# A Mamba-2 style mixer: the inter-chunk and state products change from one float32 matmul to three float32r matmuls on split operands

### Which function is being tuned?

```python
proj = jnp.einsum('bld,pd->blp', hidden_states, in_proj_w)
...
xBC = jax.nn.silu(conv)              # causal convolution over 4 tokens
...
def step(state, inp):
    dA_t, dtx_t, B_t, C_t = inp
    state = state * dA_t[..., None, None] + dtx_t[..., None] * B_t[:, :, None, :]
    y_t = jnp.einsum('bhpn,bhn->bhp', state, C_t)
    return (state, y_t)
...
yn = (yg * lax.rsqrt(var + EPS)).reshape(B, L, I) * norm_weight
yn = yn * jax.nn.silu(gate)
out = jnp.einsum('bli,di->bld', yn, out_proj_w)
```

### What does the change do?

Each operand of the inter-chunk and of the state product is split into a high part (a ScalarE copy to float32r) and a low part (a GpSimd subtraction), and the float32 matmul becomes three float32r matmuls that accumulate in the same bank. New on ScalarE for a chunk: `c_hi` and `st_hi` (chunks 2 to 7), `b_hi` and `dec_hi` (chunks 0 to 5). New on GpSimd: `c_lo` and `st_lo`, ahead of the norm of the chunk before, and `b_lo` and `dec_lo`, behind the decayed dtx. TensorE now waits for `inter_lo` and `dec_low`.

```diff
--- before.py
+++ after.py
@@ -161,11 +161,15 @@
         bc = sb("bc", [P, P])
         b_tok = sb("b_tok", [P, P])
 
+        b_hi, b_lo = sb("b_hi", [P, P], F32R), sb("b_lo", [P, P], F32R)
+        dec_hi, dec_lo = sb("dec_hi", [P, GC], F32R), sb("dec_lo", [P, GC], F32R)
         dtx = sb("dtx", [P, 2, GC])
         dtx_dec = sb("dtx_dec", [P, GC])
         dx = sb("dx", [P, GC])
         state = sb("state", [P, SEQS, GC])
 
+        c_hi, c_lo = sb("c_hi", [P, P], F32R), sb("c_lo", [P, P], F32R)
+        st_hi, st_lo = sb("st_hi", [P, GC], F32R), sb("st_lo", [P, GC], F32R)
         y = sb("y", [P, GC])
         ssq = sb("ssq", [P, 2])
         var_eps = sb("nvar", [P, 2])
@@ -229,6 +233,8 @@
         inter_step, y_done, state_step, state_done = sem("inter_step"), sem("y_done"), sem("state_step"), sem("state_done")
         squared, nvar_done, rstd_done, yn_done = sem("squared"), sem("nvar_done"), sem("nrstd_done"), sem("yn_done")
         gated = sem("gated")
+        inter_hi, inter_lo = sem("inter_hi"), sem("inter_lo")
+        dec_high, dec_low = sem("dec_high"), sem("dec_low")
         stored = [sem("stored0"), sem("stored1")]
         x_ahead = sem("x_ahead")
         params_loaded, masks, params_done, a_exp = sem("params_loaded"), sem("masks"), sem("params_done"), sem("a_exp")
@@ -341,9 +347,24 @@
             def decayed(g, k):
 
                 pool.wait_ge(dtx_done, NT * g + k + 1)
-                need(pool, multiplied, NT * g + k)
+                need(pool, dec_low, MOVES * g + k)
                 pool.tensor_tensor(heads(dtx_dec[:, :]), heads(dtx[:, k % 2, :]),
                                    per_head(mix.decay, k, g), ALU.mult).then_inc(dec_done, 1)
+
+            def decayed_low(g, k):
+                pool.wait_ge(b_copied, MOVES * g + k + 1)
+                pool.tensor_tensor(b_lo[:, :], b_tok[:, :], b_hi[:, :].bitcast(F32), ALU.subtract)
+                pool.wait_ge(dec_high, MOVES * g + k + 1)
+                pool.tensor_tensor(dec_lo[:, :], dtx_dec[:, :], dec_hi[:, :].bitcast(F32),
+                                   ALU.subtract).then_inc(dec_low, 1)
+
+            def inter_low(g, k):
+
+                pool.wait_ge(inter_hi, (NT - SEQS) * g + k - SEQS + 1)
+                toks = slice(chunk_tile(k) * P, (chunk_tile(k) + 1) * P)
+                pool.tensor_tensor(c_lo[:, :], xbc[:, XT + 1, toks], c_hi[:, :].bitcast(F32), ALU.subtract)
+                pool.tensor_tensor(st_lo[:, :], state[:, k % 2, :], st_hi[:, :].bitcast(F32),
+                                   ALU.subtract).then_inc(inter_lo, 1)
 
             def norm(g, k):
 
@@ -414,10 +435,13 @@
                         norm(before, mult)
                     if START <= s:
                         k = s - START
+                        if k >= SEQS:
+                            inter_low(g, k)
                         if k:
                             norm(g, k - 1)
                         if k < MOVES:
                             decayed(g, k)
+                            decayed_low(g, k)
 
             pool.memset(eps[:, :], NORM_EPS).then_inc(constants, 1)
             if first_half:
@@ -489,13 +513,28 @@
             def b_tokens(g, k):
                 act.wait_ge(bc_done, NT * g + k + 1)
                 need(act, multiplied, NT * g + k)
-                act.activation(b_tok[:, :], bank_bg[:, 0:P], ACT.Copy).then_inc(b_copied, 1)
+                need(act, dec_low, MOVES * g + k)
+                act.activation(b_tok[:, :], bank_bg[:, 0:P], ACT.Copy)
+                act.activation(b_hi[:, :], bank_bg[:, 0:P], ACT.Copy).then_inc(b_copied, 1)
+
+            def decayed_high(g, k):
+                act.wait_ge(dec_done, MOVES * g + k + 1)
+                need(act, multiplied, NT * g + k)
+                act.activation(dec_hi[:, :], dtx_dec[:, :], ACT.Copy).then_inc(dec_high, 1)
 
             def square(g, k):
                 act.wait_ge(y_done, NT * g + k + 1)
                 need(act, y_turned, NT * (g - 1) + k + 1)
                 act.activation(yn[:, k, :], y[:, :], ACT.Square, scale=GC ** -0.5,
                                accum_out=ssq[:, k % 2:k % 2 + 1]).then_inc(squared, 1)
+
+            def inter_high(g, k):
+
+                act.wait_ge(multiplied, NT * g + k)
+                act.wait_ge(state_done, MOVES * g + k - SEQS + 1)
+                toks = slice(chunk_tile(k) * P, (chunk_tile(k) + 1) * P)
+                act.activation(c_hi[:, :], xbc[:, XT + 1, toks], ACT.Copy)
+                act.activation(st_hi[:, :], state[:, k % 2, :], ACT.Copy).then_inc(inter_hi, 1)
 
             def scale_y(g, k):
                 act.wait_ge(rstd_done, NT * g + k + 1)
@@ -582,12 +621,16 @@
                         split_next_hi(g, s, last)
                         if k < NT - 2:
                             load_cum(g, k + 2)
+                        if k >= SEQS:
+                            inter_high(g, k)
                         if k:
                             square(g, k - 1)
                         if k < MOVES:
                             b_tokens(g, k)
                         if k:
                             scale_y(g, k - 1)
+                        if k < MOVES:
+                            decayed_high(g, k)
 
             for t in range(NT):
                 high(2 * t)
@@ -896,7 +939,6 @@
 
             def mult(g, k):
                 t = chunk_tile(k)
-                toks = slice(t * P, (t + 1) * P)
                 pe.wait_ge(attn_done, NT * g + k + 1)
                 pe.wait_ge(dtx_done, NT * g + k + 1)
                 need(pe, y_done, NT * g + k)
@@ -905,12 +947,15 @@
                     mm = pe.matmul(bank_y[:, h * HD:(h + 1) * HD], attn[:, k % 2, h, :],
                                    dtx[:, k % 2, h * HD:(h + 1) * HD], start=True, stop=True)
                 if k >= SEQS:
-                    pe.wait_ge(state_done, MOVES * g + k - SEQS + 1)
-                    mm = pe.matmul(bank_inter[:, :], xbc[:, XT + 1, toks], state[:, k % 2, :], start=True, stop=True)
+                    pe.wait_ge(inter_lo, (NT - SEQS) * g + k - SEQS + 1)
+                    pe.matmul(bank_inter[:, :], c_hi[:, :], st_hi[:, :], start=True, stop=False)
+                    pe.matmul(bank_inter[:, :], c_hi[:, :], st_lo[:, :], start=False, stop=False)
+                    mm = pe.matmul(bank_inter[:, :], c_lo[:, :], st_hi[:, :], start=False, stop=True)
                 if k < MOVES:
-                    pe.wait_ge(b_copied, MOVES * g + k + 1)
-                    pe.wait_ge(dec_done, MOVES * g + k + 1)
-                    mm = pe.matmul(bank_state[:, :], b_tok[:, :], dtx_dec[:, :], start=True, stop=True)
+                    pe.wait_ge(dec_low, MOVES * g + k + 1)
+                    pe.matmul(bank_state[:, :], b_hi[:, :], dec_hi[:, :], start=True, stop=False)
+                    pe.matmul(bank_state[:, :], b_hi[:, :], dec_lo[:, :], start=False, stop=False)
+                    mm = pe.matmul(bank_state[:, :], b_lo[:, :], dec_hi[:, :], start=False, stop=True)
                 mm.then_inc(multiplied, 1)
 
             def turn(g, k, drain=False):
```

### What did one profiled run look like?

One profiled execution on the slowest core, in us unless ns is written; L12 is line 12 of the kernel. 1 busy time (PEld: TensorE's weight loads), 2 busy tenths in 40 slices (PEclk: granted clock), 3 DMA queues, 4 the chain that ended last, 5 costly groups with the idle time before them and its releaser, 6 DMA issues. The chain is left out here.

```text
span 3166.9 us, 46751 instructions
## 1 busy us (share of the span) xinstructions
PE 3087.4 (97%) x15048; PEld 2533.2 (80%) x15048; DVE 2423.1 (77%) x4252; ACT 1183.5 (37%) x1890; POOL 469.4 (15%) x515
## 2 busy tenths in 40 slices
PE   7999999999999997999999999999997999999998
PEld 6888888888888886888888888888885888888776
DVE  7777786877787787887877778687876888677877
ACT  3433343434333343433333434343333223244433
POOL 3311020201011121420111102020111000001112
PEclk9999999999999998999999999999998999999999
DMA  3322222232322214313222222223222444456654
GB/s 129 118 80 87 81 67 87 67 99 64 102 74 79 87 61 128 123 61 103 72 86 83 76 86 67 86 70 96 68 85 93 143 143 145 141 193 216 212 198 173
DMA packets 168068, 335.13 MB, mean 106 GB/s; under 512 B 14193, under 2 KB 84977, under 8 KB 167921
## 3 DMA queue, kind: packets, MB, share of 16 engines
q1 hardware_dynamic: 140880, 246.95, 24.8%
q10 hardware_dynamic: 22944, 71.84, 6.6%
q0 software_dynamic: 4096, 14.68, 1.2%
HBM read 288.85 MB, written 44.56 MB: 105 GB/s over the span
## 5 line engine op out<-in xcount | busy, mean ns | idle before, releaser
L876 PE MATMUL bank<-x_hi,w_hi 128*128 128x512 f32 x2560 | 1025.8, 401 | 0.5 <-DVE acc L637 0.5
L878 PE MATMUL bank<-x_hi,w_lo 128*128 128x512 f32 x2560 | 1001.5, 391 | 0.0
L877 PE MATMUL bank<-x_lo,w_hi 128*128 128x512 f32 x2560 | 997.2, 390 | 0.0
L637 DVE SCALAR_TENSOR_TENSOR acc<-bank,conv_w,acc 128x511 f32<-128x511 f32 (+2 forms) x576 | 431.0, 748 | 334.7 <-ACT acc L453 307.9
L878 PEld LDWEIGHTS bank<-x_hi,w_lo 128*128 128x128 f32 x2560 | 480.4, 188 | 105.0
L877 PEld LDWEIGHTS bank<-x_lo,w_hi 128*128 128x128 f32 x2560 | 481.9, 188 | 93.6
L876 PEld LDWEIGHTS bank<-x_hi,w_hi 128*128 128x128 f32 x2560 | 481.4, 188 | 92.7 <-issue 1.3
L1383 PE MATMUL bank<-wo_hi,y_hi 128*128 128x512 f32 x1024 | 402.7, 393 | 26.6 <-DVE wo_lo L1250 23.3
L1384 PE MATMUL bank<-wo_lo,y_hi 128*128 128x512 f32 x1024 | 400.6, 391 | 0.0
L1385 PE MATMUL bank<-wo_hi,y_lo 128*128 128x512 f32 x1024 | 400.4, 391 | 0.0
L453 ACT ACTIVATE acc<-bank,tap_par 128x512 f32<-128x512 f32 x192 | 149.3, 777 | 616.2 <-PE bank L878 594.2
(11 more groups left out here) (164 smaller groups left out, 3617.4 us busy)
## 6 DMA issues: line engine op xcount, KB each, us to landing
w_raw<-in_w_in SPq DMA_DIRECT2D x160, 512.0 KB, 3.6
cum_b<-cum_scratch ACTq DMA_DIRECT2D x128, 512.0 KB, 3.8
y_raw<-y_scratch SPq DMA_DIRECT2D x128, 512.0 KB, 3.4
y_scratch<-gate SPq DMA_DIRECT2D x128, 256.0 KB, 2.4
wo_raw<-in_w_out SPq DMA_DIRECT2D x128, 256.0 KB, 3.5
xbc<-in_x SPq DMA_DIRECT2D x16, 512.0 KB, 3.7
yn<-in_x SPq DMA_DIRECT2D x16, 512.0 KB, 3.7
o_sb<-in_x POOLq DMA_DIRECT2D x16, 512.0 KB, 6.1
```

Source lines behind the costliest of these rows:

```text
L637: dve.scalar_tensor_tensor(acc[:, s % 2, back:], bank_proj[s % 2][:, 0:SEQ - back], mix.conv_w[:, g, m, 3 - back:4 - back], acc[:, s % 2, ...
L876: pe.matmul(out, w_hi[m % 2][:, k, :], hi, start=(k == 0), stop=False)
L877: pe.matmul(out, w_hi[m % 2][:, k, :], lo, start=False, stop=False)
L878: mm = pe.matmul(out, w_lo[m % 2][:, k, :], hi, start=False, stop=(k == KT - 1))
```

### How fast was the old version?

| | |
|---|---|
| median of 3 runs | 3168.56 us (3164.49 to 3169.48) |
| profiled execution, its own time | 3168.56 us |
| its span in the profile | 3166.9 us |
| TensorE (PE) busy | 3087.4 us, 97% |
| VectorE (DVE) busy | 2423.1 us, 77% |
| ScalarE (ACT) busy | 1183.5 us, 37% |
| GpSimd (POOL) busy | 469.4 us, 15% |
| mean granted TensorE clock | 0.989 of full speed |

### Faster or slower?

The kernel now needs 1.4% more time.

The changed kernel takes 3214.91 us (median of 4 runs, 3212.64 to 3216.81) against 3169.02 us (4 runs, 3164.49 to 3169.67): the ratio is 1.0145, with a 95% interval of 1.0133 to 1.0157. It is 46 us slower.

What follows compares the result with a forecast made beforehand. The prediction took TensorE to set the time where the change acts. Four chunks gaining, three losing a little and one losing 1.5 us made about 1.1 us lost a group, some 17 us over 16 groups: 3185 us, range 3145 to 3235.

Steps and rivals of the forecast that it cites:

- the likeliest case: Whole kernel: slower, chance 0.57, against 0.33 for faster and 0.10 for within 0.2%.
- The split products are cheaper, 0.68 us in place of 0.89, 39 us in all if TensorE never waits: TensorE's inter-chunk and state products: three split matmuls take 0.68 us, returning 0.2 us for each of 192 products.
- Four of eight chunks gain 0.2 each: First two and last two chunks of a group: 0.2 us gained each.
- One chunk loses about 1.5: Chunk with its decayed tile finished only at 743.13: added chain ends near 745.2, losing 1.3 to 1.9 us, booked as 1.5.
- Three chunks lose 0 to 0.3: Three of a group's eight chunks: low part ready 734.2 to 735.2, wanted at 734.1; 0 to 0.3 us lost each.
- The subtraction of the state may hold the norm back by half a microsecond, in the one chunk: GpSimd's queue in the chunk booked at 1.5 lost: new state subtraction ahead of the normalisation may add half a microsecond.
- The strongest way to the other side, 25 of 39 us kept: Subtractions take 1.05 us and the long chain has slack elsewhere: TensorE keeps about 25 of 39 us, kernel 3143 us.

### Why was the prediction right in its direction and too small in its size?

The kernel took 3214.9 us where 3185 us was forecast, with a range of 3145 to 3235: slower, as the likeliest case said, by 46 us and not by 17.

**The main cause.** TensorE waits, in the state product, for the low part of the decayed dtx: 52.8 us in 57 waits, where nothing of the kind stood before. Two things make it late. The first is the chain that the split adds behind the decayed tile, 2.02 us in the mean (ScalarE copy 0.63 us, GpSimd subtraction 1.28, the hand-overs between them). The second is that the decayed tile itself comes later: measured from the first product of its chunk, it ended 1.94 us ahead in chunk 2 and now ends 1.23 behind, and it moved by 0.41 and 0.44 us in chunks 3 and 4 and by 0.6 in chunk 5 (in the 9 groups whose clock stayed up there). This second part comes from the other half of the change, the split of the inter-chunk product: with that product alone put back to float32 the tile in chunks 3 to 5 came within 0.07 us of where it had been, and the kernel lost 0.53% and not 1.45%. With the state product alone put back the loss was gone (ratio 0.9979); this took away the wait and two GpSimd subtractions together. What tells the wait from VectorE's load is another run: with all waits and all splitting kept and half of VectorE's differences (its cum_b minus cum for the heads of a chunk) left out in chunks 2 to 7, the ratio was still 1.0113 of the 1.0145. So the late low part costs about four fifths of the loss even where VectorE has room.

**A second limit stands right behind it, and the prediction did not see it.** VectorE had little room before the change: between one chunk's products and the next it was idle for 0.23 us of the 9.75 in chunk 4, and for 1.15 and 0.95 in chunks 3 and 5; after the change for 0.08, 0.27 and 0.15. The GpSimd subtractions of B and dtx lengthened its eight differences from 2.44 to 3.67 us in chunks 4 to 6. With all of the splitting work done but TensorE back on the unsplit tiles and its old waits, the kernel was as slow (ratio 1.0162), waiting for VectorE's attn instead; without those two subtractions it fell to 1.0040. So the two do not add: 1.13% with the wait and half the differences, 1.62% with VectorE's load and no such wait, 1.45% with both. The 1.62% also holds the dearer float32 products, which are worth about 1% where nothing waits. No run kept the cheaper products and removed the wait alone, so what that would win is not shown.

Step by step:

- *The split products are cheaper, 0.68 us in place of 0.89, 39 us in all if TensorE never waits.* Right in kind, too large. With triples on operands that lay ready the kernel gained 30 us (ratio 0.9904). The first of three float32r matmuls behind a float32 one is followed after 0.31 us, not after 0.23, so a single product takes 0.78 us and a pair 1.47 where 1.36 was put. The Trainium skill, "FP8 and Floating Point Precision", § TensorE Precision Notes, gives true float32 four passes through the array; an estimate from that, three quarters of the 0.91 us of a float32 product, is 0.68, and the trace shows 0.69 only behind another triple.
- *Four of eight chunks gain 0.2 each.* The right chunks; the three of them that were measured gained 0.14 to 0.19.
- *One chunk loses about 1.5.* The right chunk and the mechanism that was named, a decayed tile that takes 1.99 us and a wait of 1.5 us behind it; that the number fits is partly luck. The forecast took the lateness of the low part, 1.3 to 1.9 us, as the loss, though the 0.4 us that the cheaper pair gives back has to come off it: by its own terms the chunk should have lost 0.9 to 1.5. Measured, the low part was ready 1.63 us after TensorE could have used it, and the chunk lost 1.46 us in the 9 groups whose clock stayed up. The mean of 1.67 holds TensorE's lower clock in the 7 others, which the forecast did not have.
- *Three chunks lose 0 to 0.3.* This is the step that failed. They lost 0.61, 0.63 and 0.75, 2.0 us a group where some 0.5 was put, and 16 groups of the difference make 25 of the 29 us that were missing; the rest is chunk 4 and the smaller gains. The forecast added the chain to the decayed tile's time in the kernel before, and put the effect of the other new work on that time at nothing in these chunks. In chunk 3 it booked the low part at the early end of its window, 2.5 us behind the first product; it was ready after 3.27, of which 0.27 is the chain (2.02 us and not 1.75) and 0.41 the later decayed tile. By the trace before, chunk 2 would not have waited at all, as its decayed tile lay ready 1.94 us ahead of the first product. With the inter-chunk product alone put back, the three chunks gained 0.18 and lost 0.20 and 0.16: without the later tile the forecast for them would have held, though those chunks then have one cheap product and not two. In 7 of the 16 groups TensorE's granted clock was at its lower level behind chunk 4's wait (0.51); there chunk 5 did not wait, and its loss is the lower clock.
- *The subtraction of the state may hold the norm back by half a microsecond, in the one chunk.* In that chunk this was about right: the norm began 0.31 us after its square was ready, where it had been 0.08, and the decayed tile came 0.44 later. But the same work stands in chunk 2, where the norm was held back by up to 2.2 us, 1.8 in the mean: the copies c_hi and st_hi stood behind the exponential and the weight copy in ScalarE's queue, GpSimd's c_lo took 1.53 us beside VectorE, where its median is 0.46, and in one such group the square had been ready at 729.35 when the norm began at 731.57. With the inter-chunk product put back chunk 2 took 9.58 us in place of 10.36. This is also why the halves do not add: the state split alone costs 0.53%, the inter-chunk split alone gains 0.21%, together they cost 1.45%.
- *The strongest way to the other side, 25 of 39 us kept.* It had the subtraction at 1.05 us and slack elsewhere. The subtraction took 1.28, and there was next to no slack: in chunks 3 to 5 VectorE, on which the next decayed tile depends, was idle for 0.08 to 0.27 us.

What is left of the cause: the run with half the differences still had GpSimd's work beside VectorE's additions (the last addition to y took 1.02 us in the mean where it took 0.69 before). How much of its loss is this lengthening of the path by shared access, how much the two added hand-overs and how much the clock was not separated. An attempt to take the subtraction from GpSimd by giving it to ScalarE did not separate it either: the kernel took 3250.4 us (ratio 1.0267), and ScalarE's gate then stood behind the copies, so that VectorE waited 1.97 us for it.

### What carries over to other kernels?

A split that makes a product cheaper on the engine that bounds the kernel is paid for in latency: write down when the operand is ready now, add each hand-over, and compare with when the engine will want it after its own gain. Then ask whether the tile at the head of that chain still comes when it did: here the other half of the change moved it by 0.4 to 3.2 us. Where the answer is a window, do not book its good end, and count how many chunks have it; where it is a wait, take off what the cheaper product gives back. Ask too of every other engine that has no idle time in those chunks whether the new work touches its memory accesses: a wait that is removed uncovers the next limit, and here the next limit lay at the same place.

### What did the runs show of the hardware that was not expected?

A VectorE tensor_scalar on float32 tiles in SBUF can be held for as long as a GpSimd instruction beside it. The eight differences of a chunk took 1.65 us with no GpSimd instruction beside them, 2.44 with the decayed tile beside them and 3.67 with the decayed tile and dec_lo; one of them took 276 ns in the median and up to 1310, and a GpSimd subtraction of 128x512 took 1279. It is not always VectorE that is held. Before the change the decayed tile started 0.12 us behind VectorE's low part of the weights (two inputs, 1.21 us) and took 1.99 us, where it took 1.05 beside the differences. After the change, in chunk 2, the low part of the weights started 0.24 us behind GpSimd's subtraction of the state, and it was VectorE's instruction that took 2.13 us. In both cases the one that started later was the one held. The Trainium skill, "GPSIMD Engine Reference", § Key points, names this contention, for VectorE instructions in a 2-port mode or with two SBUF inputs, and the Trainium skill, "VectorE: DVE Perf Modes", § Mode 2×_2P, puts tensor_scalar from SBUF among the former; the trace agrees, with the numbers above.

After the longest waits the granted clock of TensorE fell to its lower level, 1.2 GHz, for a short stretch: in the changed kernel it was 0.51 right behind chunk 4's wait in the last group of the second half.

```profile
2433.50:2436.80 3.30, 3.30 (x12) 2.82 (x13) 2.83 (x7) 1.86 (x3) 0.78 (x2) 0.51 0.39 153
2437.00:2442.00 5.00, 5.00 (x23) 4.13 (x22) 5.00 (x9) 1.78 (x5) 3.54 (x4) 1.00 0.01 2
```

It happened in 7 of the 16 groups. From chunk 4's state product to the first product of chunk 5 these took 8.6 us where the others took 7.05, but most of it came back, as chunk 5, coming later, no longer waited for its low part: chunks 4 and 5 together took 22.2 us where the others took 21.7. The mean granted clock went from 0.989 to 0.986.
